# Two relative-score adds of GpSimd and one exponential of ScalarE move to other places in the head loop of a vision tower

**Profiler page.** How to read it: one execution, slowest core, us unless ns; L and a number is a source line. 1 busy time by engine, 2 the same in 40 slices (tenths; PEclk the granted TensorE clock), 3 DMA queues, 4 the chain that set the end, 5 groups by cost and what they waited for, 6 DMA issues and landing times. The chain is left out here.

```text
span 3795.1 us, 65967 instructions
## 1 busy us (share of the span) xinstructions
PE 2923.5 (77%) x18104; PEld 1932.9 (51%) x18104; DVE 3458.8 (91%) x14013; ACT 1882.1 (50%) x6025; POOL 1965.2 (52%) x3174
## 2 busy tenths in 40 slices
PE   2668878778887888787787878887888878865676
PEld 2445555555555555555555555555555545543323
DVE  6699999999999999999999999999999999999212
ACT  1345555555555555555564555555555645543100
POOL 1336565655655565656565565556565555554100
PEclk9688989898988888888988898898888898887667
DMA  6022223232322222232223222232223222234399
GB/s 199 37 87 89 84 84 95 80 94 76 95 84 81 90 90 90 81 95 79 94 80 93 81 89 83 88 97 76 93 79 95 81 89 81 87 120 137 116 389 318
DMA packets 362023, 396.18 MB, mean 104 GB/s; under 512 B 88851, under 2 KB 350518, under 8 KB 359734
## 3 DMA queue, kind: packets, MB, share of 16 engines
q1 hardware_dynamic: 357046, 387.78, 32.1%
q10 hardware_dynamic: 4608, 4.20, 0.3%
HBM read 202.62 MB, written 189.27 MB: 103 GB/s over the span
## 5 line engine op out<-in xcount | busy, mean ns | idle before, releaser
L1751 DVE MAX8 top<-shared 128x8 f32<-128x256 f32 x3456 | 1286.1, 412 | 0.0
L1759 DVE MATCH_REPLACE8 shared<-top,shared 128x256 f32<-128x256 f32 x3072 | 1232.6, 409 | 0.0
L1387 ACT ACTIVATE shared<-bank 128x512 f32<-128x512 f32 (+2 forms) x800 | 382.1, 486 | 460.5 <-PE bank L1285 174.5
L1315 PE MATMUL bank<-shared 128*64 128x256 f32 x3072 | 497.2, 452 | 57.3 <-ACT shared L1387 48.8
L992 POOL TENSOR_SCALAR shared<-shared,rsum 128x256 f32<-128x256 f32 x512 | 239.8, 481 | 575.8 <-DVE rsum L1773 550.5
L974 POOL TENSOR_SCALAR shared<-scores,top 128x256 f32<-128x256 f32 x256 | 293.4, 1146 | 293.6 <-DVE top L1749 280.8
L984 POOL TENSOR_SCALAR spare<-spare,rsum 128x128 f32<-128x128 f32 (+1 forms) x512 | 227.8, 464 | 236.1 <-DVE rsum L1653 236.1
L1315 PEld LDWEIGHTS bank<-shared 128*64 128x64 f32 x3072 | 217.2, 156 | 257.0 <-issue 146.5
L966 POOL TENSOR_TENSOR scores<-scores,rel_in 128x512 f32<-128x512 f32 x256 | 323.1, 1284 | 16.2 <-ACT scores L1387 14.4
L1273 PE MATMUL bank<-xnT,wqk 128*128 128x256 f32 x1024 | 305.1, 451 | 26.1 <-ACT xnT L1387 26.1
L1528 ACT ACTIVATE shared<-scores,nmax 128x256 f32<-128x256 f32 x512 | 241.3, 497 | 84.5 <-POOL nmax L946 76.7
(11 more groups left out here) (213 smaller groups left out, 6718.6 us busy)
## 6 DMA issues: line engine op xcount, KB each, us to landing
rel_scr<-rel_sb SPq DMA_DIRECT2D x256, 383.0 KB, 2.5
rel_in<-rel_scr SPq DMA_DIRECT2D x256, 256.0 KB, 3.0
att_scr<-shared SPq DMA_DIRECT2D x256, 256.0 KB, 2.1
shared<-att_scr SPq DMA_DIRECT2D x256, 127.0 KB, 2.2
spare<-in_w SPq DMA_DIRECT2D x18, 1024.0 KB, 13.8
w<-in_w SPq DMA_DIRECT2D x18, 1024.0 KB, 12.7
fc<-in_w SPq DMA_DIRECT2D x14, 1024.0 KB, 13.0
wqk<-in_w SPq DMA_DIRECT2D x7, 1024.0 KB, 14.0
```

Source lines behind the costliest of these rows:

```text
L1315: ins = pe.matmul(outs[i], v, probsT1[:, i, kc, :], start=(kc == 0), stop=(k > 0 and kc == NT - 1))
L1387: act.activation(dst, src, ACT.Copy, **kw).then_inc(done, 1)
L1751: last[t] = ch.step(dve.max(top[:, h % 2, t, r, :], src))
L1759: last[t] = ch.step(dve.match_replace(work[:, t, :], top[:, h % 2, t, r, :], src, NEG))
```

**Timings so far.**

- median of 3 runs: 3799.58 us (3797.29 to 3802.99)
- the profiled execution: 3797.17 us, its span 3795.1 us
- VectorE busy: 3458.8 us (91% of the span)
- GpSimd busy: 1965.2 us (52%)
- TensorE busy, matmuls: 2923.5 us (77%)
- ScalarE busy: 1882.1 us (50%)

**Task.**

```python
scores = jnp.einsum('bhid,bhjd->bhij', q, k) * SCALE          # 16 heads, 256 x 256, DH 64
rel_k = rel_k_emb[dist]
scores = scores + jnp.einsum('bhid,ijd->bhij', q, rel_k)
top_vals = jax.lax.top_k(scores, TOPK)[0]                     # TOPK = 64
threshold = top_vals[..., -1:]
scores = jnp.where(scores < threshold, -jnp.inf, scores)
attn = jax.nn.softmax(scores, axis=-1)
...
for i in range(ORDER):                                        # ORDER = 3
    a_v = jnp.einsum('bhij,bhjd->bhid', attn, v_curr)
    if i == 0:
        a_v = a_v + jnp.einsum('bhij,ijd->bhid', attn, rel_v)
    v_curr = a_v
    res = res + alphas[i][None, :, None, None] * v_curr
```

**Change tried.** The even head's `rel_add` moves ahead of `scale(h - 1)` in the same odd slot. The odd head's `rel_add` moves to the start of the next, even slot (in the last slot of a turn it stays, behind `scale`). On ScalarE `scores_leave` of the next pair moves ahead of the odd head's `exp1`. No work is added or taken away.

```diff
                             if h % 2 and p == 4 * h + 2:
+                                for j in n.makes(h):
+                                    rel_add(2 * j)
                                 if now is not None:
                                     scale(h - 1)
-                                for j in n.makes(h):
-                                    rel_add(2 * j)
+                                if h == H1 - 1:
+                                    for j in n.makes(h):
+                                        rel_add(2 * j + 1)
+                            if h % 2 == 0 and p == 4 * h:
+                                for j in n.makes(h - 1):
                                     rel_add(2 * j + 1)
...
                         if now is not None and h % 2:
                             exp1(h - 1)
-                            exp1(h)
                         for j in n.makes(h):
                             if h % 2 == 0:
                                 qk_out(j)
...
                             if h % 2:
                                 scores_leave(2 * j)
                                 scores_leave(2 * j + 1)
+                        if now is not None and h % 2:
+                            exp1(h)
```

**Effect.** Change in run time: -2.8%.

| | before | after |
|---|---|---|
| median | 3799.58 us (3 runs), 3798.43 us (with a fourth) | 3693.62 us (4 runs, 3684.76 to 3696.07) |
| ratio to before, of the means | | 0.9718 (0.9699 to 0.9736) |
| profiled execution, span | 3797.17 us, 3795.1 us | 3692.49 us, 3690.4 us |
| VectorE busy | 3458.8 us | 3327.5 us |
| VectorE idle (span less busy) | 336.3 us | 362.9 us |

What follows compares the result with a forecast made beforehand. The prediction took VectorE to bound the turns, so the gain was its select no longer held by GpSimd's adds: 3799.6 - 129.3 + 15 = 3685 us, range 3667 to 3715 us.

Steps and rivals of the forecast that it cites:

- The select is held by the adds: VectorE's select at the end of odd slots seems to stand still while a two-input GpSimd add runs, ending some 0.3 us after.
- It is the adds that count: The 129.3 us of stall hang on the select's overlap with GpSimd's adds; no gain was counted for ScalarE's order.
- The size of the hold: VectorE's 256 selects take 250.4 us; at 473 ns each they would take 121.1, so 129.3 us are stall.
- Both adds have to leave: In odd slots the change takes both GpSimd adds away from the select; the 129.3 us were counted for both together.
- Leftovers of 15 us: Loss kept where first-layer work delays the even add, and in each turn's last slot: 15 us of the 129.
- The stronger rival: Select waits for postponed exponentials, 2 us in 127 odd slots: 254 us lost against 129 won, 3925 us; slower had 0.03.
- The milder rival: GpSimd's normalisation lands on the select and holds it, 0.94 instead of 1.1 us per slot, about 3780 us; no separate chance.

**Why the prediction was right, and where its sum went another way.**

The main cause: VectorE bounds the turns, and its select, an instruction with two inputs in SBUF at the end of each odd slot, was held by GpSimd's two adds of relative scores. Before, the first tile of a select took 1.59 us in the slot that was read and ended 0.28 us after the adds; in the slot read after the change, where no add runs beside it, it takes 0.49. All 256 selects took 250.4 us before and 118.6 after, and VectorE's busy time fell by 131.3 us; the span fell by 104.7.

- *The select is held by the adds and not by a semaphore or by data.* Right. With the adds moved away, but two adds on unrelated data put in their place, the selects took 243.9 us again and the kernel 3872.6 us.
- *It is the adds that count, and not ScalarE's new order.* The forecast named the adds alone as the source. Right: with ScalarE's new order alone, and both adds in their old place, the kernel took 3796.89 us, 0.9998 of before.
- *The size of the hold, 129.3 us by taking each select at its minimum of 473 ns.* Near enough: the selects lost 131.8 us. The sum mixed two measures, though. The 250.4 us count the overlap of consecutive instructions once, the 473 ns are a whole duration. By durations alone the hold was 138.0 us (256 times 1012 less 473 ns); 131.3 of it went, and with a mean of 499 ns now 6.7 are left.
- *Both adds have to leave.* The forecast argued from the two moves together. With the odd head's add alone moved to the next slot the kernel took 3694.97 us, against 3693.62 for the whole change. The add that stayed kept 31.2 us of hold in the selects, but the wait for the exponentials stayed at 1.5 us.
- *Leftovers of 15 us, as selects still held in crowded slots and in the last slot of a turn.* This step failed, in kind and in size. As holds 6.7 us are left; the larger loss was 26.6 us of idle time, 24.4 of it a wait of VectorE for an even head's exponentials, which the forecast did not have: it had checked that the odd head's exponentials, which move, keep ahead of the select, and they do. The wait comes by another way. In the sixth slot first-layer work makes the even head's add late, and the add now stands ahead of a normalisation. This normalisation then runs beside the select and is held itself (1.70 us instead of 0.94), and so the next one, at the head of a chain (normalisation, spill to HBM and back, TensorE, ScalarE), ends 2.9 us after the inversion that it needs and not 2.0. In the turn that was read that chain took 23.7 us between two inversions of VectorE, where VectorE has 22.0 us of work. With that one add put ahead of the first layer's normalisations the wait fell from 29.8 to 7.8 us and the kernel took 3676.45 us. So the crowded slot was the right place to look, but it cost mainly by its delay of a chain and not by the select. That the time still came within 9 us of the forecast of 3685 us owes something to luck: an allowance made for one loss was taken up by another.
- *The stronger rival, that the select comes to wait for the odd head's postponed exponentials (254 us, from 127 slots; there are 128).* It did not happen: VectorE's idle time before the selects is 10.6 us in all, before the change and after it.
- *The milder rival, that the normalisation lands on the select and holds it.* It did not happen in most slots: the select's median is 482 ns. That an instruction with one input can hold it is shown: with four multiplies on other data beside it the selects took 190.0 us, 71.4 more than after the change, and the kernel 3840.24 us; about half of the kernel's loss is waits.

The Trainium skill, SBUF — State Buffer, section "SBUF: two separate sides", states that VectorE and GpSimd share one pair of ports, and that a VectorE instruction with two SBUF inputs and a GpSimd instruction that reads SBUF exclude each other for a whole instruction. For the adds the traces agree: the select took 1.59 us against 0.49, and ended 0.28 us after the add beside it. For the multiplies with one input they agree too: among four in a row the select's first tile ended 0.27 us after the third of them, its second tile 0.27 us after the fourth, and the fourth took 0.78 us instead of 0.62.

What stays open: the even head's add was not moved alone. The chain behind the normalisation was read from timelines, and only its start was changed in a run; why its later part also grew in some turns is not known, nor where the last 7.8 us of the wait come from.

**What to carry to other kernels.**

When one instruction of the bounding engine shows durations from 473 to 1598 ns at one shape, look at what the other engines run at that moment; moving an instruction by a few microseconds can be worth more than shortening it. Move as little as needed: here one of the three moves had the whole gain. Then price the time won against the chains that VectorE waits for: it became faster by 1 us in each odd slot, and for a chain that had made it wait in 6 of 16 turns, 5.4 us in all, it then waited in 14 turns, 28.9 us in all.

**What the runs showed of the hardware that was not expected.**

The hold goes both ways. In the sixth slot of the kernel after, GpSimd's normalisation of two tiles took 1.70 us instead of 0.94 while the two tiles of VectorE's select ran, from 1896.50 to 1897.37; its first tile, begun just before them, ended 0.35 us after them. It is so in 14 of the 16 turns. And the hold goes by single instructions: between two of GpSimd's multiplies a waiting select went ahead. The searches of VectorE, which read one tile, were not touched by the adds: in the kernel after, the 415 MAX8 that ran beside an add took 412 ns on average, the others 412 to 413.
